# A gated adapter kernel on eight cores, without the 64 products ahead of TensorE's first sum

## The diff under test

The 24 products ahead of the wait for the sorted sequences are taken out, and so are the 8 after each of the five reads of a rank. The waits and the reads stay. The products wrote the first 128 columns of a PSUM tile that is overwritten later, and nothing read them.

```diff
-WARM = 24
-WARM_BETWEEN = 8
...
             pe.wait_ge(ident_ready, 1)
             pe.wait_ge(weights_indexed, 1)
 
-            def warm(count):
-                for _ in range(count):
-                    pe.matmul(u_ps[:, 0, 0:P], ones[:, :], ones[:, :], start=True, stop=True)
-
-            warm(WARM)
-
             pe.wait_ge(sorted_ready, 1)
             rank = [0] * SECOND
             for s in range(SECOND, N):
                 rank.append(pe.value_load(rank_at[0:1, s:s + 1], min_val=0, max_val=R - 1))
-                warm(WARM_BETWEEN)
             total("b0")
             float_down(0, [(7, total, "w0")])
             float_down(1, [(3, total, "x0")])
```

## The computation

```python
def reference(x, role, W_down, b_down, W_up, b_up, gamma, beta):
    h = einsum('bsh,bhk->bsk', x, W_down[role]) + b_down[role][:, None, :]
    h = gelu(h, approximate=False)
    u = einsum('bsk,bkh->bsh', h, W_up[role]) + b_up[role][:, None, :]
    y = x + u
    mean = y.mean(-1, keepdims=True)
    var = square(y - mean).mean(-1, keepdims=True)
    return (y - mean) * rsqrt(var + 1e-5) * gamma[role][:, None, :] + beta[role][:, None, :]
```

## Where the time went without the edit

| | us |
|---|---|
| time, median of 3 runs (lowest to highest) | 152.18 (152.0 to 152.4) |
| the profiled execution's own time | 151.87 |
| its span (core 1, the slowest) | 150.0 |
| spans of cores 0 to 7 | 136.4, 150.0, 137.7, 145.0, 136.7, 135.7, 149.6, 149.0 |
| mean granted clock of TensorE, cores 0 to 7 | 0.945, 0.906, 0.933, 0.927, 0.932, 0.931, 0.808, 0.808 |
| core 1: PE busy, DVE busy, ACT busy, POOL busy | 110.5, 89.1, 68.7, 48.3 |

### Its profile

One profiled execution on the slowest core, in us unless ns is written; L12 is line 12 of the kernel. 1 busy time (PEld: TensorE's weight loads), 2 busy tenths in 40 slices (PEclk: granted clock), 3 DMA queues, 4 the chain that ended last, 5 costly groups with the idle time before them and its releaser, 6 DMA issues.

```text
span 150.0 us, 1754 instructions; the slowest of 8 cores (135.7 to 150.0 us)
## 1 busy us (share of the span) xinstructions
PE 110.5 (74%) x498; PEld 53.6 (36%) x498; DVE 89.1 (59%) x192; ACT 68.7 (46%) x95; POOL 48.3 (32%) x57
## 2 busy tenths in 40 slices
PE   0195199910999999599674799969999999998000
PEld 0294134400445435244231345534444544543000
DVE  0710961004796793308989856733699879737940
ACT  3003374006795897357749539539423505112000
POOL 4087977740005407730100200001102364601540
PEclk9999659985579999999999789999999999999955
DMA  2048999999997998999840210000000333330113
GB/s 22 7 115 186 251 311 154 285 377 378 296 255 228 312 262 193 263 366 307 331 176 0 82 60 0 4 0 0 0 0 4 142 140 140 140 140 2 78 62 140
DMA packets 5787, 23.29 MB, mean 155 GB/s; under 512 B 905, under 2 KB 905, under 8 KB 5010
## 3 DMA queue, kind: packets, MB, share of 16 engines
q0 software_dynamic: 5472, 23.07, 49.3%
q1 hardware_dynamic: 306, 0.11, 0.8%
HBM read 18.98 MB, written 4.19 MB: 155 GB/s over the span
## 4 chain that ended last, share of the span: by engine, by line
PE 42%; DVE 21%; another core or an unknown queue 12%; ACT 7%; issue 6%; DVEq 4%; DMA 2%; POOL 1%; POOLq 1%; SPq 0%; ACTq 0%
PE z_ps L926 18%; PE u_ps L938 15%; PE z_ps L909 5%; DVE weights L645 4%; DVE rows L705 3%; ACT weights L388 3%; ACT weights L392 2%; DMA const<-consts 2%; PE hT_ps L890 2%; DVE rows L732 2%; DVE rows L740 2%; PE u_ps L945 1%; DVE bias_rows L603 1%; POOL norm L297 1%
## 5 line engine op out<-in xcount | busy, mean ns | idle before, releaser
L938 PE MATMUL u_ps<-weights,hT 128*128 (+1 forms) x192 | 44.1, 379 | 0.4 <-DVE weights L645 0.3
L926 PE MATMUL z_ps<-weights,x 128*128 (+1 forms) x144 | 34.2, 393 | 2.2 <-DVE x L665 1.3
L938 PEld LDWEIGHTS u_ps<-weights,hT 128*128 128x128 f16 x192 | 18.5, 98 | 21.5 <-DVE weights L645 1.0
L926 PEld LDWEIGHTS z_ps<-weights,x 128*128 128x128 f16 x144 | 14.3, 101 | 19.7 <-issue 5.8
L909 PE MATMUL z_ps<-stage,xT 128*128 128x512 f32 x32 | 19.3, 764 | 0.0
L301 POOL DMA_INDIRECT out<-rows,row_at x8 | 9.1, 1136 | 29.0 <-DVE rows L740 28.8
L297 POOL TENSOR_TENSOR norm<-norm,minus_half 128x1 f32<-128x1 f32 x8 | 6.4, 804 | 36.2 <-ACT norm L434 35.8
L431 ACT ACTIVATE spread<-rows,moments 128x1024 bf16<-128x1024 f32 x7 | 8.0, 1143 | 15.4 <-DVE moments L708 15.4
L392 ACT ACTIVATE weights<-stage,w_scale 128x1024 f16<-128x1024 f32 (+1 forms) x6 | 8.5, 1424 | 12.5 <-DVE w_scale L618 12.5
L388 ACT ACTIVATE weights<-stage 128x1024 bf16<-128x1024 f32 (+1 forms) x6 | 8.0, 1335 | 12.3 <-DMA stage<-w_down,quarter_at 12.1
L740 DVE SCALAR_TENSOR_TENSOR rows<-rows,norm,gamma_beta_at 128x1024 f32<-128x1024 f32 x8 | 10.3, 1284 | 3.1 <-POOL norm L297 2.1
(11 more groups left out here) (102 smaller groups left out, 131.1 us busy)
## 6 DMA issues: line engine op xcount, KB each, us to landing
rows<-x,half_row_at POOLq DMA_INDIRECT x8, 13.9
out<-rows,row_at POOLq DMA_INDIRECT x8, 3.4
xT<-x,half_row_at POOLq DMA_INDIRECT x6, 16.7
stage<-w_down,quarter_at POOLq DMA_INDIRECT x4
weights<-w_up,quarter_at POOLq DMA_INDIRECT x4
rows<-biases SPq DMA_DIRECT2D x1, 54.0 KB
const<-consts SPq DMA_DIRECT2D x1, 47.5 KB, 3.2
weights<-w_down,half_at POOLq DMA_INDIRECT x2, 15.9
```

What stands on the lines that cost most here:

```text
L926: pe.matmul(z_ps[:, s % 2, :], x16[:, s % 2, a, c * P:(c + 1) * P], w_at(rank[s], DOWN, w, c * K, K), start=(c == 0 and a == HI and w == H ...
L938: pe.matmul(u_ps[:, s % 2, n * BANK:(n + 1) * BANK], hT[:, s % HTRING, a, c, :], w_at(rank[s], UP, w, c * H + n * BANK, BANK), start=(c == ...
```

## On the chip

The edit saved 5.6% of the run time.

| | kernel before | kernel after |
|---|---|---|
| time, median (lowest to highest) | 152.29 us (152.0 to 152.91, 4 runs) | 144.37 us (143.26 to 144.98, 4 runs) |
| ratio, 95% interval | | 0.9439 (0.9376 to 0.9501) |
| the profiled execution's own time | 151.87 us | 144.24 us |
| its span, slowest core | 150.0 us (core 1) | 142.4 us (core 7) |

The change made the kernel 5.6% faster. Two more executions of it took 143.71 and 158.39 us.

The account below looks back on a forecast made before the run. The prediction took VectorE, through `bound`, to set the first needed sum's start; 0 us from the path plus 0 us from the clock left the time near 152.2 us. Forecast 152.1 us, 8 in 10 between 149.5 and 154.3 us.

Parts of the forecast that it names:

- Removed from the path: 0 us: Products at 6.77 to 14 us fill TensorE's idle time; VectorE's `bound` sets the first needed sum's start: 0 us saved.
- The 9.0 us stall: VectorE standing still 9.0 us behind an unnamed releaser, 30 to 40 us; TensorE waits 7.2 us for `xpow`, giving room.
- The doubt: If the 9.0 us stall is late instruction fetches, 128 fewer TensorE instructions could make a stall shrink, grow or appear.
- The clock's part: First float32 products start at 18.3 us at 1.2 GHz, 2.4 GHz about 4 us later, as before: 0 us.
- The rival on slower cores: Later clock rise or new fetch stall on cores at 149.6 and 149.0 us: 2 us more, about 153.6; slower: 0.32.

## Afterwards

### Why the prediction was wrong

The prediction was no change, 152.1 us, between 149.5 and 154.3; the kernel took 144.37 us.

**"Removed from the path: 0 us" failed.** It was argued from where the products stood: TensorE had nothing else to do from 6.8 to 14 us, and the first needed sum waited for VectorE. That part was right: after the change that sum starts at 18.80 us on the slowest core, before at 18.30. But the products had a cost that doesn't appear beside them. On the slowest core of before, TensorE finished the first two sums at 18.49 and 26.80 us, and their signals, for which VectorE waited alone, are recorded at 24.94 and 34.56, 6.5 and 7.8 us later. VectorE went on behind the second at 34.59; without the products it went on at 28.09, 0.03 us after the sum's end and 6.5 us sooner. These late signals are the main cause of the gain; the other 1.1 of the 7.6 us by which the span shrank are not traced. With only the first 24 of the 64 products kept, over by 10 us, the kernel took 144.75 us with the signals in time; with all 64 moved to 1 to 7 us it took 145.14 us on a chip where the kernel before took 152.35 and the kernel without them 144.08; with 8 more after each read (104 in all) VectorE went on behind the first signal at 34.81 us instead of 24.96, though the kernel's time stayed near 153 us, as the second signal was then in time.

**The 9.0 us stall was taken as given.** The prediction saw that VectorE stood still for 9.0 us behind a releaser with no name, and counted the stall as room for TensorE instead of asking what VectorE waited for in the code. The only wait there is for TensorE's own count of finished sums, and TensorE's row for the sum had ended long before. With that question the stall would have been a late signal of TensorE, with the products among what could delay it. The Trainium skill, "Perfetto Trace Analysis", section "Per-instruction lifecycle", says that the end shown for a TensorE instruction is an estimate and that its semaphore update follows only once PSUM has acknowledged the write. By that, the end shown for a product doesn't date its signal; the trace agrees, with updates recorded 6.5 and 7.8 us after the shown ends.

**The doubt named the wrong carrier.** The prediction held that late instruction fetches might explain the stall. With 64 products of 2 columns instead of 128 the stream was the same, instruction for instruction, and a 16 KB packet of TensorE's code was still fetched between 30 and 40 us, as before; the kernel took 145.36 us, near the 144.37 of none. In the kernel before that fetch started at 38.99 us, behind both late signals, and VectorE started within 0.03 us of each update, so its own code was there. Fetches don't explain the late signals.

**The clock's part was right in kind and a little too small.** The prediction said that the products don't keep the clock, that full speed would come as before without them, and that even a rise 1 us later would cost only 0.5 us. The rise came at 24.75 us instead of 22.73, on the slowest core of each. After the change the second sum starts at 27.89 us instead of 26.63, so 1.3 us later, of which 0.5 is its later start at 18.80; the rest, 0.8 us, goes with fewer float32 products in 20 to 25 us (8 against 10). That comes off the gain. It shows in the kernel with the first 24 products too (second sum at 27.75 us).

**The rival on slower cores didn't come.** The two cores at 149.6 and 149.0 us were at a granted clock of 0.81 (two cores of the same die were not). With the late signals gone they alone would have held that execution at about 151.5 us (149.6 and the 1.9 us between span and time). In 12 executions of the kernel without the products no core showed it. It isn't needed for the 152 us of before: 25 executions of it on one chip had a median near 152 us and no core's mean clock under 0.87. Nor does moving the products early avoid it: on a third chip cores at 0.76 to 0.82 held that kernel at 152.9 us and more in five of six executions. The kernel without products didn't run on that chip, so what it does to this clock is not settled.

**What delays the signals is not shown.** The runs say when they are late: with 64 products of 128 columns, over half of them at 10 to 14 us while the DMA engines were at 0.75 to 0.95 of full load, and not with 16 products of 512 columns at the same place. With 64 products of 2 columns the first signal was 3.3 us late, of which VectorE lost only 0.49, and the second was in time. So neither the columns nor the number of instructions alone sets the delay, and whether the fewer columns or the end 1.7 us earlier made the difference is open. So is whether only the signal was late, or TensorE's write as well.

One candidate is the recording itself. In each of the ten traces the four cores of one die hold 1256 to 1267 records of semaphore updates, and not one signal of a sum is late on them. The four of the other die hold 1035 to 1177, and every late signal is there, with the 64 products and without them. The Trainium skill, "NOTIFIC — the notification-queue block", section 7.1, says that inside this block records are never dropped but hold back the engine that makes them. A guess from there is that TensorE's records pile up once their writes compete with the DMA traffic, and that both its signals and, with 104 products, its own instructions (one in 0.75 us, idle for no reason that the profile names) are then late. The traces agree in kind, with engine and signals held up on the die where records are missing, but missing records are not what that rule has, and nothing here proves the guess: all executions listed were recorded, so whether an unrecorded one has these 8 us was not tried.

### What to carry to other kernels

Work put into an engine's idle time isn't free because nothing waits for it: what it leaves behind can delay the signals of the work after it. Where a waiter starts long after the instruction that its code waits for has ended, treat the gap as that instruction's late signal and ask what the engine ran just before. If such products are wanted for the clock, few and wide ones, or ones that end before the DMA engines fill, had the signals of the first two sums in time here (16 of 512 columns; 24 of 128 that ended at 10 us; 64 that ended at 7 us). None of them was clearly faster than no products at all: 143.2 and 143.8 us in two of four executions and 158 and 161 in the others, 144.75 and 145.14, against 144.37.

### What the runs showed of the hardware that was not expected

- A semaphore update of TensorE can come 6 to 9 us after the end that the profile shows for its product: 18.49 to 24.94 and 26.80 to 34.56 us in the kernel before, 26.04 to 34.79 with 104 products. VectorE's own links in the same stretch (`wroot` to `w_inv` to `w_scale`) followed each other at 0.2 us.
- It hits the cores of one die only, in each trace the die on whose cores 7 to 18% of the records of semaphore updates are missing (1035 to 1177 are left of about 1265), though all cores run nearly the same program (1746 or 1754 instructions in the kernel before). Core 1 on one chip and core 7 on another were at about 150 us in nearly every execution of the kernel before, while most of the others stayed at 135 to 140 us.
- Late signals of the same kind, 1.0 and 5.0 us, remain in the kernel after on its two long cores, 5 and 7 (on core 7 the longer one is recorded at 60.40 us for a sum over at 55.39).
- TensorE itself can be held with nothing in the profile to name: with 104 products, one 128-column product in 0.75 us from 13.56 us on, where 64 of them took 5.45 us, 0.085 us each, when they ran early.
- A granted clock of 1.00 at the start of a trace may only mean that no change has been recorded yet: 8 float32 products in 5 us and then 15 in 5 us stood under the same 1.00, and weight loads went from 0.33 to 0.19 us where the record begins, at 24.75 us.
